# First aggregation matrix in halves, its rows shared by two engines, filler products on TensorE, other step orders

## The edit

The first block's inc is built in two halves of 8 pieces, and TensorE starts on the first half. ScalarE normalises rows 5 to 11 of the 16 row tiles, VectorE the others. The count of block 1 comes after 4 pieces of the first product instead of 8. 56 small products are put on TensorE ahead of the first product and 20 behind it; nothing reads them. The eight zeroing pieces are issued 3, 3, 2 behind the first three loads instead of 2 behind each of four. In layer 4, ScalarE copies the transposed rows of tile 1 ahead of the relu of tile 0, and takes the root for the last routed row ahead of the relu of tile 1; TensorE does the expert steps 6 and 7 ahead of the products that spread the second part of the tile list, and VectorE steps 5 and 6 ahead of reading it.

```diff
--- before.py
+++ after.py
@@ -197,6 +197,7 @@
         mvl = sb("mvl", [P, U, 2])
         rsl = sb("rsl", [P, 2])
         mv = sb("mv", [P, NT, 2])
+        nb0 = sb("nb0", [P, NT])
         rstd = sb("rstd", [P, NT])
         nrm = sb("nrm", [P, 2, P])
         rden = sb("rden", [P, 2])
@@ -250,7 +251,7 @@
         bank += [banks67[:, 0:512], banks67[:, 512:1024]]
 
 
-        names = """b2_in b2_cut_ready b2_stored b2_rows_zero b2_rows_in sign_ready ln0_done y_scaled y_stats_done
+        names = """b2_in b2_cut_ready b2_stored b2_rows_zero b2_rows_in sign_ready ln0_done y_scaled y_stats_done inc_half_ready nb0_ready ln0_act_done
             zeros_ready x0_zeroed const_in consts mask_ready count_done nrm_ready head_ready inc_ready prod_done x1_done vector_link pool_link
             stats_ready rstd_ready ln_ready tr_done xts_ready proj_done gnn_in tiles_ready tiles_spread
             et_in x1_zeroed xT_ready totals0_read ov_link row1_ready max_ready pick_ready rank_done slot_ready counts_done over_ready
@@ -272,6 +273,7 @@
         y_out = [sem(f"y_out{i}") for i in range(V)]
         back_in = [sem(f"back_in{i}") for i in range(V)]
         back_used = sem("back_used")
+        BY_ACT = range(5, 12)
         PAST = 16 * (E0 // V)
 
         late_T = [xT[:, :, h * P:(h + 1) * P] for h in range(2)]
@@ -319,8 +321,8 @@
                 sp.wait_ge(s["inc_ready"], t + 1)
                 load_adj(t + 4, adj4[c % 4], adj4_in[c % 4])
                 if c < 4:
-                    zero_rows(2 * c)
-                    zero_rows(2 * c + 1)
+                    for b in range(3 * c, min(3 * c + 3, E0 // 8)):
+                        zero_rows(b)
                 else:
                     zero_piece(t - 4)
 
@@ -643,7 +645,11 @@
             sqrt_count(0, 0, False)
             sqrt_var(1)
             mask_adj(1, 0, 1)
-            sqrt_count(1, 1, False)
+            act.wait_ge(s["nb0_ready"], 1)
+            for t in BY_ACT:
+                if t == BY_ACT[2]:
+                    sqrt_count(1, 1, False)
+                act.activation(rowsP[:, t, 0:D], xs[:, t, :], ACT.Identity, scale=rstd[:, t:t + 1], bias=nb0[:, t:t + 1]).then_inc(s["ln0_act_done"], 1)
             mask_adj(2, 0, 2)
             sweep(act, aggregation_step, 0, 4, 12, NT, 4)
 
@@ -806,10 +812,10 @@
             copy_T(2 * NT + last - 1, last - 1, 0, False, late_T[0])
             copy_x1(0, 0, False)
             tanh_o(last, last % 2)
+            copy_x1(1, 1, False)
             relu_h(0, 0, False)
-            copy_x1(1, 1, False)
+            sqrt_row(2 * NT + last, last)
             relu_h(1, 1, False)
-            sqrt_row(2 * NT + last, last)
             copy_x1(2, 0, True)
             copy_w1(2, 0, True)
             copy_T(2 * NT + last, last, 1, False, late_T[1])
@@ -943,10 +949,30 @@
                 link(dve.tensor_tensor(b2_rest[:, :], b2_rest[:, :], b2_cut[:, 1, :], ALU.subtract))
                 dve.tensor_copy(b2_cut[:, 2, :], b2_rest[:, :]).then_inc(s["b2_cut_ready"], 1)
 
+            def first_head(h):
+
+                n = slice(h * N // 2, (h + 1) * N // 2)
+                v = lambda a: a[:, n].rearrange("p (t i) -> p t i", i=P)
+                dve.wait_ge(s["nrm_ready"], 1)
+                return dve.scalar_tensor_tensor(out=v(inc_buf[:, 0, :]), in0=nrm[:, 0, :].unsqueeze(1).to_broadcast([P, NT // 2, P]), scalar=1.0,
+                                                in1=v(adj4[0]), op0=ALU.max, op1=ALU.mult)
+
+            def first_inc(h):
+
+                n = slice(h * N // 2, (h + 1) * N // 2)
+                return dve.scalar_tensor_tensor(out=inc_buf[:, 0, n], in0=adj4[0][:, n], scalar=0.0, in1=inc_buf[:, 0, n], op0=ALU.is_gt, op1=ALU.add)
+
+            link(first_head(0))
+            first_inc(0).then_inc(s["inc_half_ready"], 1)
             dve.wait_ge(s["rstd_ready"], 1)
             link(dve.reciprocal(rstd[:, :], rstd[:, :]))
-            heads(0, 0, False)
-            for t in range(NT):
+            dve.scalar_tensor_tensor(out=nb0[:, :], in0=mv[:, :, 0], scalar=-1.0, in1=rstd[:, :], op0=ALU.mult, op1=ALU.mult).then_inc(s["nb0_ready"], 1)
+            for t in range(0, BY_ACT[0]):
+                normalise(rowsP[:, t, 0:D], t).then_inc(s["ln0_done"], 1)
+            first_head(1).then_inc(s["head_ready"], 1)
+            dve.wait_ge(s["head_ready"], 1)
+            first_inc(1).then_inc(s["inc_ready"], 1)
+            for t in range(BY_ACT[-1] + 1, NT):
                 normalise(rowsP[:, t, 0:D], t).then_inc(s["ln0_done"], 1)
             heads(1, 1, False)
 
@@ -1329,10 +1355,11 @@
             dve.tensor_tensor(ws[:, 0, :], mx2[:, :, 1], mx2[:, :, 0], ALU.subtract).then_inc(s["scores_ready"], 1)
             expert_step1(3, 3, 0)
             other_tiles()
-            expert_step1(4, 4, 0)
+            for t in range(4, 7):
+                expert_step1(t, t, 0)
             other_rows()
             dve.wait_ge(s["et_in"], 2)
-            sweep(dve, expert_step1, 5, NA + 2, NA + 2 + (T1 - NA - 2) // V * V, T1 + 2, V)
+            sweep(dve, expert_step1, 7, NA + 2, NA + 2 + (T1 - NA - 2) // V * V, T1 + 2, V)
             weigh1()
             for r in range(NT // 2):
                 dve.wait_ge(back_in[r], 16 * (NT // V) + 16 * TOPK)
@@ -1361,11 +1388,16 @@
                 last.then_inc(s["count_done"], 1)
 
             def first_product():
-                pe.wait_ge(s["inc_ready"], 1)
+                pe.wait_ge(s["inc_half_ready"], 1)
                 for j in range(NT):
+                    if j == NT // 4:
+                        count(1, 1, False)
                     if j == NT // 2:
-                        count(1, 1, False)
-                    pe.wait_ge(s["ln0_done"], j + 1)
+                        pe.wait_ge(s["inc_ready"], 1)
+                    if j in BY_ACT:
+                        pe.wait_ge(s["ln0_act_done"], j - BY_ACT[0] + 1)
+                    else:
+                        pe.wait_ge(s["ln0_done"], j + 1 if j < BY_ACT[0] else j + 1 - len(BY_ACT))
                     last = pe.matmul(bank[2][:, 0:D + 1], inc_buf[:, 0, j * P:(j + 1) * P], rowsP[:, j, 0:D + 1], start=(j == 0), stop=(j == NT - 1))
                 last.then_inc(s["prod_done"], 1)
 
@@ -1376,7 +1408,11 @@
 
             count(0, 0, False)
             pe.matmul(bank[7][:, 0:E0], ones_b[:, :], zero_b[:, :], start=True, stop=True)
+            for j in range(56):
+                pe.matmul(bank[6][:, 0:P], ones_b[:, :], ones_b[:, :], start=True, stop=True)
             first_product()
+            for j in range(20):
+                pe.matmul(bank[6][:, 0:P], ones_b[:, :], ones_b[:, :], start=True, stop=True)
             count(2, 0, True)
             pe.wait_ge(s["const_in"], 16 * CONSTS)
             for c in range(DC):
@@ -1713,8 +1749,6 @@
             hidden1(5, 1, True)
             rows_in(6, 6, 0)
             down1(4, 0)
-            pe.wait_ge(s["tiles_ready"], 2)
-            spread_tiles(bank[7])
 
             def expert_step1(t, c, i):
                 if c == NA - 1:
@@ -1726,7 +1760,11 @@
                 if within(t - 1, T1):
                     down1(t - 1, (c - 1) % U)
 
-            sweep(pe, expert_step1, 6, NA - 1, NA - 1 + (T1 - NA) // V * V, T1 + 1, V)
+            for t in range(6, 8):
+                expert_step1(t, t, 0)
+            pe.wait_ge(s["tiles_ready"], 2)
+            spread_tiles(bank[7])
+            sweep(pe, expert_step1, 8, NA - 1, NA - 1 + (T1 - NA) // V * V, T1 + 1, V)
 
 
 # ---- launch: layouts alone
```

## The program it belongs to

```python
# layer 1: aggregation of normalised rows
cur = layernorm(x)                                   # 2048 x 256
mask = adj > 0
head = mask / max(sqrt(sum(mask, axis=-1)), 1e-12)
inc = adj + head
x = x + (inc @ cur) / sum(inc, axis=-1)
# layer 2: 64 routed experts (top 2, hidden 128) and a shared one
x = x + ffn0(layernorm(x))
# layer 3: graph attention over adj
x = x + gnn(layernorm(x), adj, adj)
# layer 4: 8 routed experts (top 2, hidden 256), with bias and a layer norm of each expert's output
xf = layernorm(x); topv, topi = top_k(xf @ Wg, 2)
h = relu(einsum('td,edh->teh', xf, W1) + b1)
y = layernorm(einsum('teh,ehd->ted', h, W2) + b2) * gamma + beta
x = x + sum(softmax(topv) * take(y, topi))
```

## Where the time went without the edit

| what | value |
|---|---|
| time, median of 3 runs | 711.81 us (711.55 to 712.34) |
| profiled execution | 714.34 us, its span 712.6 us |
| TensorE (PE) busy | 644.3 us, 90% |
| VectorE (DVE) busy | 488.6 us, 69% |
| ScalarE (ACT) busy | 330.4 us, 46% |
| GpSimd (POOL) busy | 320.0 us, 45% |
| chain that ended last | PE 74%, DVE 10%, issue 4%, POOL 4%, DMA 3%, ACT 2% |
| zeroing pieces of the slots | 8 of 771.0 KB, 13.7 us from issue to landing |
| blocks of adj | 24 loads of 1024.0 KB in the adj_buf group, 4.9 us to landing |

### One profiled run, no edit

The page is one execution under the profiler, slowest core; times in us unless marked ns, Lnnn a source line. Parts: engine busy times, 40 slices in busy tenths (PEclk is TensorE's granted clock), DMA queues, the critical chain, the costliest instruction groups (busy, mean ns, idle before and its releaser), DMA issues.

```text
span 712.6 us, 14930 instructions
## 1 busy us (share of the span) xinstructions
PE 644.3 (90%) x3915; PEld 564.8 (79%) x3916; DVE 488.6 (69%) x1324; ACT 330.4 (46%) x691; POOL 320.0 (45%) x466
## 2 busy tenths in 40 slices
PE   1899999999999999979999999999999997999920
PEld 0788788888899999868888888888888886888810
DVE  5788688886555454577588787777767745666657
ACT  5566465512233333238625434444444437687820
POOL 2004688885366556700000355445554435655530
PEclk9999999999999999989999999999999999999975
DMA  9999788992499999482181123222322026443128
GB/s 339 297 262 351 243 259 271 391 399 71 133 334 309 300 296 309 158 293 63 31 320 63 60 97 111 90 74 75 128 86 81 15 81 199 124 123 109 60 89 296
DMA packets 61020, 131.64 MB, mean 185 GB/s; under 512 B 9283, under 2 KB 39255, under 8 KB 54566
## 3 DMA queue, kind: packets, MB, share of 16 engines
q1 hardware_dynamic: 48694, 107.88, 46.3%
q0 software_dynamic: 8016, 16.83, 6.7%
q10 hardware_dynamic: 4256, 6.29, 2.5%
HBM read 88.76 MB, written 45.22 MB: 188 GB/s over the span
## 4 chain that ended last, share of the span: by engine, by line
PE 74%; DVE 10%; issue 4%; POOL 4%; DMA 3%; ACT 2%; SPq 1%; ACTq 0%; POOLq 0%; DVEq 0%
PE bank L1616 14%; PE bank L1611 13%; PE bank L1374 9%; PE bank L1513 8%; PE bank L1674 5%; PE bank L1532 4%; PE bank L1685 3%; PE bank L1507 3%; PE bank L1582 2%; PE bank L1584 2%; PE banks L1447 2%; PE bank L1447 2%; PE bank L1390 1%; DMA w_sb<-pairs_dram 1%; DVE inc_buf L868 1%
## 5 line engine op out<-in xcount | busy, mean ns | idle before, releaser
L460 POOL COPY mx<-mxr 128x2 f32 (+1 forms) x29 | 27.9, 961 | 235.5 <-DVE ixr L913 235.4
L1616 PE MATMUL bank<-rowsP,inc_buf 128*128 128x257 f32 x512 | 116.5, 380 | 0.0
L1611 PE MATMUL bank<-rowsQ,adj_buf 128*128 128x258 f32 x512 | 115.0, 382 | 0.0
L1374 PE MATMUL bank<-rowsP,inc_buf 128*128 128x257 f32 x480 | 112.3, 386 | 0.0
L1611 PEld LDWEIGHTS bank<-rowsQ,adj_buf 128*128 128x128 f32 x512 | 95.5, 189 | 14.0
L1616 PEld LDWEIGHTS bank<-rowsP,inc_buf 128*128 128x128 f32 x512 | 95.6, 189 | 13.6 <-issue 0.2
L1374 PEld LDWEIGHTS bank<-rowsP,inc_buf 128*128 128x128 f32 x480 | 89.8, 192 | 12.1
L478 POOL DMA_INDIRECT x_dram<-xio,slot x64 | 65.8, 1029 | 32.1 <-issue 22.7
L506 POOL DMA_INDIRECT pairs_dram<-slbc,idx_t x64 | 60.2, 940 | 43.4 <-DVE slbc L1043 29.1
L560 POOL DMA_INDIRECT pairs_dram<-slbc,idx_t x39 | 39.6, 1015 | 30.8 <-POOL idx_t L553 14.1
L739 ACT ACTIVATE negs<-negs 128x2048 f32<-128x2048 f32 x16 | 30.6, 1911 | 39.0 <-DVE negs L1224 39.0
(11 more groups left out here) (230 smaller groups left out, 1366.5 us busy)
## 6 DMA issues: line engine op xcount, KB each, us to landing
adj_buf<-in_adjb SPq DMA_DIRECT2D x24, 1024.0 KB, 4.9
x_dram<-rowsQ SPq DMA_DIRECT2D x16, 1028.0 KB
wm<-in_moe SPq DMA_DIRECT2D x32, 384.0 KB, 3.8
w_sb<-in_moe SPq DMA_DIRECT2D x32, 384.0 KB
w_sb<-in_adjb SPq DMA_DIRECT2D x8, 1024.0 KB, 7.6
x_dram<-rowsQ SPq DMA_DIRECT2D x8, 771.0 KB, 13.7
xio<-x_dram SPq DMA_DIRECT2D x64, 96.4 KB, 3.4
adj_buf<-x_dram SPq DMA_DIRECT2D x39, 128.5 KB, 2.1
```

Of the source, the lines that this page charges most:

```text
L1374: last = pe.matmul(bank[2 + half][:, 0:D + 1], inc_buf[:, half, j * P:(j + 1) * P], rowsP[:, j, 0:D + 1], start=(j == 0), stop=(j == NT - 1))
L1611: last = pe.matmul(bank[2 + half][:, 0:DA], adj_buf[:, half, j * P:(j + 1) * P], rowsQ[:, j, 0:DA], start=(j == 0), stop=(j == NT - 1))
L1616: last = pe.matmul(bank[half][:, 0:D + 1], inc_buf[:, half, j * P:(j + 1) * P], rowsP[:, j, 0:D + 1], start=(j == 0), stop=(j == NT - 1))
```

## A guess before measuring

The prediction took TensorE to bound the kernel. Its terms, 1.0 (start) + 3.5 (hole behind the first scatter) + 1.3 + 3.2 (layer 4) = 9.0 us, gave a forecast of 702.8 us, between 698 and 708.

## Measured

New time over old: 0.9933, so faster.

The changed kernel took 707.15 us (median, 706.73 to 707.5) against 712.08 us (711.55 to 712.72) of the kernel before: a ratio of 0.9933 with a 95% interval of 0.992 to 0.9946, so 4.9 us less. It is faster, inside the stated range though near its upper end of 708, and by little more than half of the 9.0 us that the terms gave.

A forecast was written before the change was run, and what follows sets the result against it.

The forecast's parts named there:

- The two holes of layer 4: In layer 4: 1.3 us from the last row's earlier root, 3.2 us from the tile list wait and slow products behind it.
- I keep 1 us of the 5.5: Layer 1 start: the mask of block 2 starts about 5.5 us sooner, of which 1 us survives the saturated transfers.
- land at about the time they do now: Layer 1: adj blocks 6 and 7 queue longer behind 2.3 MB of zeros, so they land about as before.
- the transfers are what takes the start gain: Layer 1: transfers saturated from 35 to 53 us, at 259 GB/s, so not all of the 5.5 us survives.
- The hole behind the first scatter: Layer 1: earlier zeroing saves TensorE's 1.8 us wait at 74.4 and slow products behind it, 3.5 us, all on the path.
- The filler products cost nothing: On TensorE: the filler products lie in holes and cost nothing themselves.
- the rival at 714 us: Zeros delay the adj blocks until TensorE loses more than four holes give back, about 714 us; slower was given 0.03.

## Looking back

### Why the prediction was right on the direction and its sum nearly twice the gain

The main cause of the measured 4.9 us is layer 4: its two new orders alone, in a kernel otherwise as before, took 706.89 us against 711.35 us, 4.5 us less (2.8 to 5.2). The changes in layer 1 alone took 710.23 us, 1.1 us less (0.1 to 2.0). TensorE is busy for 92% of the span, and the time won on it in layer 4 was not lost again behind it.

- **The two holes of layer 4, forecast at 1.3 and 3.2 us, together 4.5: right.** ScalarE takes the last row's root earlier, and TensorE's wait for that row fell from 1.88 to 0.82 us; the copy that was also moved ahead cut another wait from 1.30 to 0.47 us, which the prediction did not name. Two expert steps now run while VectorE works out the second tile list: the wait of 2.26 us is gone, and the 8 products behind it take 1.16 instead of 2.03 us. A new wait of 0.98 us in the second of these steps took part of it back. From the first to the last group of 8 expert products, layer 4 took 90.9 us in the trace before (587.04 to 677.98) and 86.7 us in the trace after (583.96 to 670.66), 4.2 us less. The orders alone measured 4.5 us.
- **The start, "I keep 1 us of the 5.5": right in the end, though the 5.5 was too large.** The root of block 1's count came 6.0 us sooner (20.40 for 26.43), but five of the rows that ScalarE now normalises stand between it and the mask of block 2 and take 2.56 us, 0.51 each. So that mask started 3.6 us sooner (23.03 for 26.61). Of this, about 3 us reached TensorE by 52 us. Then the full transfers took it: 308 GB/s at a DMA share of 1.06 between 35 and 53 us. The changes of layer 1 alone, the zeroing order with them, measured 1.1 us (0.1 to 2.0). The mechanism is what the runs bear out; the 1 us was not worked out from rows, and that it came so close is partly luck.
- **That the blocks 6 and 7 "land at about the time they do now": too mild.** By issue and time to landing they landed at 51.6 and 61.8 us instead of 47.7 and 58.8, 3.9 and about 3 us later than before, and ScalarE waited for them, 3.3 and 3.7 us, where it had not waited.
- **That the transfers are what takes the start gain: right, and shown in the traces by taking bytes away.** With the zeros issued 3, 3, 2, ScalarE waits 3.3 and 3.7 us for two blocks; with 2, 2, 2, 2 no block is late, but the first scatter waits 5.6 us for the zeros and TensorE 1.9 us behind it, and the time is the same (ratios 0.9933 and 0.9926). With a third of the zero bytes left out, the scatter's wait is 0.17 us and TensorE's hole is gone, and at 70 us the new start stands 3.9 us ahead of the old one, 0.9 of them slow first products of the old start, where it stood 1.0 us ahead with whole pieces. The times go the same way, 2.8 us (705.02 against 707.78) instead of 1.0 us (705.90 against 706.89), but with four to six executions each, spread over 1.4 to 1.9 us, they do not show it by themselves. The Trainium skill, page "DMA: Bandwidth & Descriptors", section "Queues, rings and completion order", has SyncE's transfers on one ring of each of the 16 engines, each consumed in ring order. The traces agree: the loads issued behind the zeros landed late, and ScalarE waited 3.3 and 3.7 us for them.
- **The hole behind the first scatter, counted at 3.5 us "all on the path": wrong, and the failed step.** The sum took a hole of 1.8 us and 1.7 us of slow products (5.40 for 3.72), behind a scatter that waited 4.73 us, from one profiled execution. Another execution with the same code in layer 1 has a wait of 2.46 us, no such hole, and 3.72 us for the same products. The reading that the scatter waited for the zeros was right: with the zeroing order changed alone, its wait is 0.18 us and the hole is gone, and ScalarE's new waits for blocks (3.1 us) did not hold TensorE up. But that kernel measured 710.91 us against 711.35, a ratio of 0.999 (0.9979 to 1.0001), so closing the hole is worth at most 1.5 us and not 3.5. The warning was on the table: the profiled execution took 714.34 us, 2.5 us over the median that was known then, and a hole that falls in one execution is one way to be there; that it was this hole is not shown. Without this term the sum is 1.0 + 4.5 = 5.5 us, close to the 4.9 us measured.
- **The filler products cost nothing: the trace agrees.** The first 56 end at 15.9 us, before the first product can start at 17.50; behind the last 20, TensorE still waited 0.18 us for a mask. Whether they win anything was not tried by itself: the first 8 products took 1.97 us, 0.25 us each, where the first 16 of the old start took 5.35, 0.33 each, and the fillers are one possible cause.

That the zeros would make TensorE lose more than it wins, the rival at 714 us, did not happen: of the 3.0 us that the start had won on TensorE, about 1 us was left in the measured times, and the kernel stayed ahead.

### What to carry to other kernels

Look at how far the profiled execution lies from the median of the timed ones before summing its holes; a hole that hangs on the landing of one transfer in a full stretch is priced at its typical length, not at the one seen. Where a queue is full, as here, an earlier start and another order of the queue chose only which engine waits; fewer bytes freed the gain. Look also at how long the issuing engine is held: here three large pieces held SyncE for 8.75 us, and the load behind them was issued only then. The holes late in this kernel, with nothing short behind them but the bounding engine, were worth about their whole length with the slow products behind them.

### What the runs showed of the hardware that was not expected

With identical code in layer 1, the first scatter, which waits for the last zeros, went out 2.3 us apart in two executions (at 66.33 and 64.07 us). TensorE then stood idle for 1.77 us, up to 74.43 us, in the one and not at all there in the other, and with it went the clock: granted 0.50 from 75 to 78 us, which is 1.2 GHz, against 1.00, 2.4 GHz, and 1.7 us more for 16 products. The Trainium skill, page "TensorE: Matmul & The Clock Gate", section "What's actually happening", says "the default state is throttled, and activity releases the throttle"; the row at 0.50 behind the hole agrees. But a hole of 1.91 us at 71.55 us, in the kernel with the zeroing pieces put back, left the 16 products behind it at 3.72 us, so a hole of a given length does not always cost its slow products. The first 16 products of the old start took 5.35, 5.38, 5.95 and 6.20 us in four executions. VectorE's rows for them took 5.25 us in all four and the granted clock reads 1.00 there, so what made them differ stays open.
